# Counting edges by half groups of 256 over 20 destinations in a graph attention kernel

## The edit

Each group is cut into two halves of 256 edges. Each half has its own lowest destination and its own range, now of 20 destinations, so there are 200 keys instead of 360. TensorE sums two chunks into columns 0 to 199 of the bank and two into columns 200 to 399. VectorE makes two additions to the table for each group instead of one, each with a start of its own read from `base_i`, and the second waits for the first. The number of comparisons, matmuls and groups is the same. The loop of `count_rest` keeps groups of 512, with windows of 20.

```diff
-WINDOW = 36
+WINDOW = 20
 KEYS = NB * WINDOW
...
             def add(g):
-                start = dve.value_load(base_i[0:1, g:g + 1], min_val=0, max_val=NPAD)
-                dve.wait_ge(summed, g + 1)
-                if g == REST_GROUP:
-                    number_rest()
-                if g:
-                    dve.wait_ge(added, g)
-                dve.tensor_tensor(at_window(start), in_window(sums[g % 2]), at_window(start), ALU.add).then_inc(added, 1)
+                for half in (0, 1):
+                    start = dve.value_load(base_i[0:1, half, g:g + 1], min_val=0, max_val=NPAD)
+                    dve.wait_ge(summed, g + 1)
+                    if g == REST_GROUP and half == 0:
+                        number_rest()
+                    if g or half:
+                        dve.wait_ge(added, 2 * g + half)
+                    dve.tensor_tensor(at_window(start), in_window(sums[g % 2], half), at_window(start), ALU.add
+                                      ).then_inc(added, 1)
...
-            link(dve.tensor_reduce(lowest_of[:, :], grouped[:, :], axis=AX.X, op=ALU.min))
+            link(dve.tensor_reduce(lowest_of[:, :], grouped[:, :].rearrange("g (h c) -> g h c", h=2), axis=AX.X, op=ALU.min))
...
-            def hits(of, u):
-                for j in range(GROUP):
-                    last = pe.matmul(of[:, 0:KEYS], lane_hot[:, u, j, :], key_hot[:, u, j, :], start=j == 0,
-                                     stop=j == GROUP - 1)
+            def hits(of, u, chunks):
+                for j in chunks:
+                    last = pe.matmul(of, lane_hot[:, u, j, :], key_hot[:, u, j, :], start=j == chunks[0],
+                                     stop=j == chunks[-1])
                 return last

             def count(g):
                 if g >= 2:
-                    pe.wait_ge(added, g - 1)
+                    pe.wait_ge(added, 2 * g - 2)
...
-                hits(sums[g % 2], g % SLOTS).then_inc(summed, 1)
+                for half in (0, 1):
+                    last = hits(sums[g % 2][:, half * KEYS:(half + 1) * KEYS], g % SLOTS,
+                                range(half * GROUP // 2, (half + 1) * GROUP // 2))
+                last.then_inc(summed, 1)
```

More of the change, by code:

```diff
@@ L222, in prepare @@
                 "lane_hot", "distance", "lowest", "absent"))
-        lowest_of, lowest_diag = sb("lowest_of", [GROUPS, 1], FP32), sb("lowest_diag", [GROUPS, GROUPS], FP32)
-        base, base_i = sb("base", [P, GROUPS], FP32), sb("base_i", [1, GROUPS], I32)
+        lowest_of, lowest_diag = sb("lowest_of", [GROUPS, 2], FP32), sb("lowest_diag", [GROUPS, 2, GROUPS], FP32)
+        base, base_i = sb("base", [P, 2, GROUPS], FP32), sb("base_i", [1, 2, GROUPS], I32)
         left, left_i, any_left = sb("left", [P, 1], FP32), sb("left_i", [1, 1], I32), sb("any_left", [1, 2], FP32)
@@ L237, in prepare @@
         sums = [banks[:, i * BANK:(i + 1) * BANK] for i in (6, 7)]
-        ps_base, ps_left = ps_s[:, 0:GROUPS], sums[0][:, KEYS:KEYS + 1]
+        ps_base, ps_left = ps_s[:, 0:2 * GROUPS], sums[0][:, 2 * KEYS:2 * KEYS + 1]
         turn = [banks[:, 0:NPAD], banks[:, 3 * BANK:3 * BANK + NPAD]]
@@ L268, in at_window, with in_window @@
             return table[:, :, bass.ds(start, WINDOW)]
-        def in_window(t):
-            return t[:, 0:KEYS].rearrange("p (h t) -> p h t", h=NB)
+        def in_window(t, half=0):
+            return t[:, half * KEYS:(half + 1) * KEYS].rearrange("p (h t) -> p h t", h=NB)
         def rest_visits(eng):
@@ L373, in _, with by_half, in_halves @@
             link = Chain(dve, order)
-            def in_groups(t):
-                return t[:, :].unsqueeze(2).broadcast_to([P, GROUPS, GROUP])
+            def by_half(t):
+                return t[:, :].rearrange("p (g h c) -> p g h c", h=2, c=GROUP // 2)
+            def in_halves(t):
+                return t[:, :, :].rearrange("p h g -> p g h").unsqueeze(3).broadcast_to([P, GROUPS, 2, GROUP // 2])
             def statistics(b):
@@ L461, in count_rest @@
                 rest = step
-                dve.wait_ge(added, GROUPS)
+                dve.wait_ge(added, 2 * GROUPS)
                 dve.wait_ge(rest_ready, 1)
@@ L509, in _ @@
             link(dve.tensor_copy(grouped[:, :], grouped_i[:, :]))
-            link(dve.tensor_reduce(lowest_of[:, :], grouped[:, :], axis=AX.X, op=ALU.min))
-            dve.tensor_scalar(lowest_diag[:, :], ident[0:GROUPS, 0:GROUPS], lowest_of[:, :], None,
-                              ALU.mult).then_inc(diag_ready, 1)
+            link(dve.tensor_reduce(lowest_of[:, :], grouped[:, :].rearrange("g (h c) -> g h c", h=2), axis=AX.X, op=ALU.min))
+            for half in (0, 1):
+                last = dve.tensor_scalar(lowest_diag[:, half, :], ident[0:GROUPS, 0:GROUPS], lowest_of[:, half:half + 1],
+                                         None, ALU.mult)
+            last.then_inc(diag_ready, 1)
             dve.wait_ge(src_in, 16)
@@ L522, in _ @@
             dve.wait_ge(base_summed, 1)
-            link(dve.tensor_copy(base[:, :], ps_base))
-            dve.tensor_copy(base_i[:, :], ps_base[0:1, :]).then_inc(base_ready, 1)
-            link(dve.tensor_tensor(by_group(step), by_group(dst_f), in_groups(base), ALU.subtract))
+            link(dve.tensor_copy(base[:, :, :].rearrange("p h g -> p (h g)"), ps_base))
+            dve.tensor_copy(base_i[:, :, :].rearrange("p h g -> p (h g)"), ps_base[0:1, :]).then_inc(base_ready, 1)
+            link(dve.tensor_tensor(by_half(step), by_half(dst_f), in_halves(base), ALU.subtract))
             link(dve.tensor_scalar(beyond[:, :], step[:, :], float(WINDOW), None, ALU.is_ge))
@@ L676, in _ @@
             pe.wait_ge(diag_ready, 1)
-            pe.matmul(ps_base, ones[0:GROUPS, :], lowest_diag[:, :], start=True, stop=True).then_inc(base_summed, 1)
-            def hits(of, u):
-                for j in range(GROUP):
-                    last = pe.matmul(of[:, 0:KEYS], lane_hot[:, u, j, :], key_hot[:, u, j, :], start=j == 0,
-                                     stop=j == GROUP - 1)
+            pe.matmul(ps_base, ones[0:GROUPS, :], lowest_diag[:, :, :].rearrange("p h g -> p (h g)"), start=True, stop=True
+                      ).then_inc(base_summed, 1)
+            def hits(of, u, chunks):
+                for j in chunks:
+                    last = pe.matmul(of, lane_hot[:, u, j, :], key_hot[:, u, j, :], start=j == chunks[0],
+                                     stop=j == chunks[-1])
                 return last
@@ L701, in count_rest @@
                     pe.wait_ge(rest_hot_ready, i + 1)
-                    hits(sums[0], 0).then_inc(rest_summed, 1)
+                    hits(sums[0][:, 0:KEYS], 0, range(GROUP)).then_inc(rest_summed, 1)
             def transposes(b):
```

## The computation

```python
def gat_conv(x, edge_index, W, a_src, a_dst, bias, heads, out_ch, concat):
    ei = _add_self_loops(edge_index, n)      # table starts as the identity
    src, dst = (ei[0], ei[1])
    ...
    e = jax.nn.leaky_relu(alpha_src[src] + alpha_dst[dst], 0.2)
    m = jax.ops.segment_max(e, dst, num_segments=n)
    e = jnp.exp(e - m[dst])
    s = jax.ops.segment_sum(e, dst, num_segments=n)
    ...
```

## Baseline

| | before |
|---|---|
| median of 3 runs | 1263.28 us (1262.0 to 1265.06) |
| the profiled execution: time, span | 1264.78 us, 1263.0 us |
| TensorE busy | 1142.6 us (90%) |
| VectorE busy | 872.1 us (69%) |
| ScalarE busy | 487.2 us (39%) |
| GpSimd busy | 183.6 us (15%) |
| VectorE's comparisons into key_hot (L429), busy | 83.6 us, 316 of them |
| TensorE's count matmuls (L681), busy | 66.1 us, 320 of them |
| VectorE idle before its additions (L440), waiting for TensorE | 9.6 us |

### Profiler output for the unedited kernel

One profiled execution on the slowest core, in us unless ns is written; L12 is line 12 of the kernel. 1 busy time (PEld: TensorE's weight loads), 2 busy tenths in 40 slices (PEclk: granted clock), 3 DMA queues, 4 the chain that ended last, 5 costly groups with the idle time before them and its releaser, 6 DMA issues. The chain is left out here.

```text
span 1263.0 us, 17526 instructions
## 1 busy us (share of the span) xinstructions
PE 1142.6 (90%) x6502; PEld 978.6 (77%) x6502; DVE 872.1 (69%) x1803; ACT 487.2 (39%) x889; POOL 183.6 (15%) x248
## 2 busy tenths in 40 slices
PE   2799999963999999999995999699999999999897
PEld 1466667843888888888884888589888988898897
DVE  7999988996799988767666699735543553365232
ACT  3878873221464465110232355323332242224110
POOL 4444442100000000000001132320020020003000
PEclk9799999986999999999997999989999999999899
DMA  4411211323631114222246112230020012003243
GB/s 140 163 63 47 76 47 63 125 109 115 224 96 59 42 55 138 71 71 70 87 135 214 34 65 74 76 100 1 18 97 5 5 47 67 1 14 105 63 151 126
DMA packets 52835, 102.88 MB, mean 81 GB/s; under 512 B 6460, under 2 KB 27296, under 8 KB 52751
## 3 DMA queue, kind: packets, MB, share of 16 engines
q1 hardware_dynamic: 47854, 96.15, 22.7%
q10 hardware_dynamic: 4608, 4.98, 1.2%
q0 software_dynamic: 288, 0.62, 0.2%
HBM read 72.18 MB, written 29.56 MB: 81 GB/s over the span
## 5 line engine op out<-in xcount | busy, mean ns | idle before, releaser
L1077 PE MATMUL banks_m<-xl,weight_m 128*128 128x257 f32 x800 | 178.0, 384 | 12.9 <-DVE weight_m L973 12.9
L1077 PEld LDWEIGHTS banks_m<-xl,weight_m 128*128 128x128 f32 x800 | 152.9, 192 | 37.5 <-DVE weight_m L973 15.6
L1655 PE MATMUL banks_x<-xl,part_high 128*128 128x512 f32 (+1 forms) x400 | 102.2, 348 | 15.1 <-DVE part_low L1477 15.1
L1011 ACT ACTIVATE weight_m<-weight_m,src_col 128x512 f32<-128x512 f32 (+1 forms) x120 | 77.1, 650 | 84.2 <-DVE weight_m L965 84.1
L965 DVE SCALAR_TENSOR_TENSOR weight_m<-level_m,src_col 128x512 f32<-128x512 f32 (+1 forms) x120 | 78.4, 655 | 20.4 <-PE banks_m L1077 10.8
L1655 PEld LDWEIGHTS banks_x<-xl,part_high 128*128 128x128 f32 x400 | 71.0, 195 | 24.8 <-DVE part_low L1477 15.6
L727 PE MATMUL banks<-weight_high,xT 128*128 128x512 f32 x240 | 87.7, 419 | 1.1 <-DVE xT L393 1.1
L727 PE MATMUL banks<-skips_high,xT 128*128 128x512 f32 x240 | 86.9, 414 | 0.0
L1256 PE MATMUL banks_m<-skips_m,xT_m 128*128 128x512 f32 (+1 forms) x480 | 85.1, 336 | 0.0
L429 DVE TENSOR_SCALAR key_hot<-key_ids,key 128x360 bf16<-128x360 f16 x316 | 83.6, 325 | 0.3 <-DVE key L529 0.3
L681 PE MATMUL banks<-key_hot,lane_hot 128*128 128x360 bf16 x320 | 66.1, 332 | 17.9 <-ACT lane_hot L618 12.1
(11 more groups left out here) (277 smaller groups left out, 2492.6 us busy)
## 6 DMA issues: line engine op xcount, KB each, us to landing
xl_rows<-xl_t SPq DMA_DIRECT2D x10, 514.0 KB, 3.2
xl<-xl_rows SPq DMA_DIRECT2D x4, 1285.0 KB, 9.8
skip<-out_p SPq DMA_DIRECT2D x10, 512.0 KB, 2.9
skip_t_m<-skip SPq DMA_DIRECT2D x10, 512.0 KB, 3.3
w_raw<-in_L_ffn_Wqk SPq DMA_DIRECT2D x6, 768.0 KB, 5.5
level_m<-levels SPq DMA_DIRECT2D x16, 256.0 KB, 3.6
xt<-in_x SPq DMA_DIRECT2D x10, 384.0 KB, 4.8
out_m<-in_x SPq DMA_DIRECT2D x10, 384.0 KB, 3.1
```

What stands on the lines that cost most here:

```text
L1011: act.activation(weight[n % WEIGHTS][:, 0:wide], weight[n % WEIGHTS][:, 0:wide], ACT.Exp, bias=src_col[:, s, head, 1:2]).then_inc(exp_read ...
L1077: last = pe.matmul(sums[r % 2][:, k, 0:HID + 1], weight[n % WEIGHTS][:, k * P:(k + 1) * P], xl[:, head, s, :], start=(s == 0), stop=(s == ...
L1655: last = pe.matmul(sums[r % 2][:, k, bank, 0:columns], of[:, k * P:(k + 1) * P], to[:, s, at:at + columns], start=(s == 0 and i == 0), sto ...
```

## Measured

Change in run time: +2.0%.

| | before | after |
|---|---|---|
| median | 1263.35 us (4 runs, 1262.0 to 1265.06) | 1288.65 us (4 runs, 1287.64 to 1289.48) |
| ratio to before | | 1.0199, 95% interval 1.0182 to 1.0217 |
| span of the profiled execution | 1263.0 us | 1287.0 us |
| last addition of a counted group starts at | 201.5 us | 226.5 us |
| VectorE busy, whole span | 872.1 us | 872.0 us |

The kernel became 25.3 us slower. The last addition of a counted group starts 25.0 us later, so all of the loss arises while edges are counted, and what follows only moves. VectorE's busy time is the same as before.

The account below looks back on a forecast made before the run. VectorE and TensorE were taken as almost full while counting. VectorE gains 31 us of adding, loses 12 of comparisons; of the 19 us left idle time takes some 10, about 9 us remain: 1272 us, between 1264 and 1281.

Parts of the forecast that it names:

- Where the change bites: First 300 us, counting edges between TensorE's products: VectorE and TensorE almost full there; everything behind the end of counting moves with it.
- Comparisons: VectorE's comparisons while counting: 160 keys fewer give 39 ns each, over 316 comparisons 12 us less.
- Additions themselves: VectorE's additions out of PSUM: 1.04 ns an element, so 358 ns for 200 columns, where one of 360 took 525 ns.
- The gap between two additions: Second addition waits 200 ns for the first; a group's adding grows from 525 to 916 ns, 31 us over 79 groups.
- Idle time takes up 10 us: VectorE's idle time until counting ends, mostly waiting for TensorE, absorbs some 10 us of the 19 us added work.
- The rival: TensorE bounds counting, the second addition's wait hides in VectorE's idle time: 1257 us; faster by over 0.2% had chance 0.12.

## Review

### Why the prediction was wrong

The forecast was 1272 us, 1264 to 1281; measured were 1288.65 us. The direction was right and the size wrong. The main cause of the outcome is the second load of a start address for each group, work of VectorE's instruction sequencer (load, register operations, assertion: 512 ns, and 0.8 us from its start to the addition it serves), which sets the pace of the groups, helped by the wait between the two additions. With only that second load left out, so that both halves were added at one address (the second half's counts in wrong columns), the kernel took 1264.44 us instead of 1288.65.

Point by point:

- **Where the change bites.** The forecast put it in the counting stage, near the limit of both VectorE and TensorE, with everything behind it only moved. That held: the last addition of a counted group started 25.0 us later, and the kernel took 25.3 us longer.
- **Comparisons.** 12 us less of VectorE were forecast, from 0.25 ns an element. Their busy time fell by 15.5 us, so the size was about right. What it was worth probably wasn't: the kernel before with its addition cut in two, two loads and the wait kept the wide comparisons (81.2 us busy against 68.1, with 3.4 us less in the additions) and took 1290.39 us, only 1.7 us more than the changed kernel. Where the sequencer set the pace, less work on the datapath shortened little. No run changed the width of the comparisons alone.
- **Additions themselves.** 358 ns each was forecast from 1.04 ns an element; they took 365 ns.
- **The gap between two additions: the step that failed.** The forecast priced the second addition's wait at 0.20 us, from the one place in the trace before where two additions stood in a row, 16 us in 79 groups, and put the second load of an address at nothing. The trace after has 30.4 us, 0.38 us a group. In that one place four comparisons stood ahead of the first addition, and the second's address load had begun at 197.6 us, 2 us before the addition at 199.69, so it was long over. In a plain group of the changed kernel it wasn't, and the gap is 0.41 to 0.46 us. The wait alone, with no second load, leaves 0.10 us. So the 0.20 us was the gap at its lowest, with the load hidden.
- **Idle time takes up 10 us: failed as well.** The forecast let VectorE's idle time absorb 10 us of the added work. Apart from that gap, idle time before the additions fell from 10.2 to 5.7 us, by 4.5 us. Idle time of a datapath isn't free time when its sequencer is what is late. With two of the four comparisons put between the additions, the gap went from 30.4 to 2.1 us, and the kernel still took 1281.4 us; with both addresses loaded ahead of the first addition it took 1306.92 us.
- **The sum with what was measured**: additions 16.2 us more busy and 30.2 us more gap, comparisons 15.5 us less, idle time 4.5 us less, 26.4 us in all, against 25.3 us. This is bookkeeping of VectorE's time, not a list of independent prices: with the wide comparisons kept, the gap was 26.7 us, not 30.4.
- **The rival: TensorE is the true bound, 15 us less work for it shows as 6 us, 1257 us.** Its count matmuls' busy time fell by 22.5 us, more than that, but it waited for VectorE's additions: in one stretch of 32 us it was busy 25.84 us where it had been 31.59. With both halves added at one address the kernel took as long as the kernel before, so even without the second load the half groups gained nothing. That they as such aren't the loss is shown by the kernel before with nothing but its addition cut in two, each part with its load and the second waiting: 1290.39 us. The same cut with one load and no wait took 1264.82 us, and with both loads and no wait 1279.66 us, so of the 25.6 us between the two the second load makes about 15 by itself.

Two places of the Trainium skill bear on it. The Trainium skill, "Advanced Engine Details and Errata", section "Sequencer and Instruction Queues", says that a sequencer reads an instruction and, if it is one for the engine, pushes it into a queue, which is 8 deep for VectorE, while a control instruction starts executing in the sequencer's microcode. The traces agree in kind: behind a long instruction of 0.95 us the additions followed each other after 0.63 us, and once that lead was used up, after 0.89 us; the depth of 8 is shown by no run here. The Trainium skill, "DMA: Bandwidth & Descriptors", section "Latency and other measured facts", gives about 600 ns as the floor of a `tensor_load`. Here the load instruction itself took 0.30 us, half of that; from its start to its assertion, at 109.0 and 109.6 us, passed about 0.6 us.

### What to carry to other kernels

An addition whose place comes from memory has a second price beside its datapath time, the sequencer's (here 512 ns of load, register operations and assertion, 0.8 us from load to use), and busy time doesn't show it: read the DVEq records and count how many address loads a round of the loop holds and how long one stretch from load to use is. In the changed kernel two stretches (1.6 us) were longer than the round's work on the datapath (1.47 us, measured with one address for both additions), and the loads set the pace. An instruction more that needed no address of its own was nearly free (5 us of busy time for 79 of them, 1264.82 us against 1263.65), while the second address made a plain group 1.77 us long instead of 1.47. The wait between the two additions also stopped the sequencer from getting ahead (for the 0.4 us of the first addition in the run with both loads first), so place an address load where the sequencer would otherwise stand at such a wait. A gap seen once must be priced by what stood before it: the one used here had four comparisons ahead of it that hid the load.

### What the runs showed of the hardware that was not expected

- A start address taken from SBUF by `value_load` costs VectorE's sequencer 299 ns of load (median 303, longest 906 over the 158 loads), 190 ns of register operations and 23 ns of assertion, and about 0.8 us from its start to the instruction that uses it, when nothing is queued.
- Filling the gap with other work doesn't hide it for long: with two comparisons between the additions the gap was gone behind a long instruction, but plain groups stayed at 1.78 us, with "issue" before additions (12.0 us in all), and the kernel took 1281.4 us.
- Loading both addresses together was dearer than one by one, 1306.92 against 1288.65 us, with the same 158 loads: between the issue of the first addition and its end the sequencer stood at the wait, where the second load had run before.
- A wait of one VectorE instruction for the one before it left 0.10 us where nothing was to be done for the second one's address. Where a register operation for it stood behind the wait the gap was 0.20 us at the least, even with the load long over.
